# Attention: the block's normalisation on GpSimd, its second scaling on ScalarE, the means in two buffers

**Profile.** The page is one execution under the profiler, slowest core; times in us unless marked ns, Lnnn a source line. Parts: engine busy times, 40 slices in busy tenths (PEclk is TensorE's granted clock), DMA queues, the critical chain, the costliest instruction groups (busy, mean ns, idle before and its releaser), DMA issues.

```text
span 1845.1 us, 57161 instructions
## 1 busy us (share of the span) xinstructions
PE 1615.5 (88%) x21680; PEld 1439.4 (78%) x21680; DVE 1729.1 (94%) x6772; ACT 886.3 (48%) x2032; POOL 351.8 (19%) x304
## 2 busy tenths in 40 slices
PE   3899988898999999978888589989999899989987
PEld 1788877787878887877888468878888788878887
DVE  5999999999999999978887699999999999999995
ACT  4444445544455554325766444444444455545531
POOL 3111111111111111036665211110111111111100
PEclk8999999999999999999999889999999999999999
DMA  5111111111111000110000011111111100111111
GB/s 159 25 24 25 25 26 25 26 25 26 25 26 25 13 17 22 25 24 1 0 0 1 1 25 30 30 31 32 31 31 31 31 21 18 27 29 31 31 31 36
DMA packets 34120, 48.92 MB, mean 27 GB/s; under 512 B 4528, under 2 KB 14896, under 8 KB 33712
## 3 DMA queue, kind: packets, MB, share of 16 engines
q1 hardware_dynamic: 33840, 45.11, 10.1%
HBM read 7.34 MB, written 4.19 MB: 6 GB/s over the span
## 4 chain that ended last, share of the span: by engine, by line
DVE 65%; PE 13%; issue 12%; ACT 3%; DMA 2%; SPq 2%; POOL 1%; DVEq 1%; ACTq 0%; POOLq 0%
DVE sg L1058 11%; DVE hot_b L1047 8%; DVE idx_y L941 6%; DVE top_y L938 5%; DVE cand_x L938 4%; DVE pos L960 4%; DVE idx_x L941 4%; PE acc L633 4%; DVE vw L1032 3%; PE gate L619 2%; DVE score L957 2%; PE gate L353 2%; DVE hot_a L1024 2%; DMA vbd<-vw 2%; SPq L541 1%
## 5 line engine op out<-in xcount | busy, mean ns | idle before, releaser
L633 PE MATMUL acc<-upw,sg 128*128 128x128 f32 x4096 | 481.3, 276 | 6.9 <-DVE sg L1058 6.6
L633 PEld LDWEIGHTS acc<-upw,sg 128*128 128x128 f32 x4096 | 468.5, 192 | 10.6 <-DVE sg L1058 10.1
L752 ACT ACTIVATE sg<-stream 128x512 f32<-128x512 f32 x512 | 302.8, 598 | 280.4 <-PE stream L597 254.3
L619 PE MATMUL gate<-vbd,hot_b 128*128 128x64 f16 x8192 | 287.3, 200 | 110.0 <-DMA vbd<-vw 76.6
L619 PEld LDWEIGHTS gate<-vbd,hot_b 128*128 128x128 f16 x8192 | 278.1, 102 | 130.6 <-issue 60.6
L595 PE MATMUL stream<-xs,down 128*128 128x128 f16 x2048 | 354.5, 220 | 4.2 <-ACT sim L746 1.0
L596 PE MATMUL stream<-xs,down 128*128 128x128 f16 x2048 | 354.1, 220 | 0.0
L597 PE MATMUL stream<-xs,down 128*128 128x128 f16 x2048 | 354.0, 220 | 0.0
L1058 DVE TENSOR_TENSOR sg<-sg,gate 128x1024 f32<-128x1024 f32 x256 | 300.4, 1216 | 21.9 <-PE gate L619 21.8
L1047 DVE TENSOR_TENSOR hot_b<-iota_b,b 128x4096 f16<-128x4096 f16 x128 | 289.5, 2283 | 0.0
L744 ACT COPY cand_x<-stream 128x64 f32<-128x64 f32 x128 | 26.7, 209 | 446.2 <-DVE idx_y L941 297.5
(11 more groups left out here) (148 smaller groups left out, 2751.4 us busy)
## 6 DMA issues: line engine op xcount, KB each, us to landing
vbd<-vw SPq DMA_DIRECT2D x128, 192.0 KB, 3.7
vbd<-vw SPq DMA_DIRECT2D x128, 64.0 KB, 2.0
out<-x_all SPq DMA_DIRECT2D x16, 256.0 KB, 3.6
sg<-down_t SPq DMA_DIRECT2D x1, 1024.0 KB, 7.6
x_all<-x SPq DMA_DIRECT2D x1, 512.0 KB, 4.2
sg<-w_gu_t SPq DMA_DIRECT2D x1, 256.0 KB, 5.1
w_qkv<-w_qkv_t SPq DMA_DIRECT2D x1, 192.0 KB, 3.3
sg<-w_queries SPq DMA_DIRECT2D x1, 128.0 KB, 4.0
```

What stands on the lines that cost most here:

```text
L619: mm = pe.matmul(o, hot_b[:, t % 2, g, :], vbd[:, t, :, g, part, :], start=(part == 0), stop=(part == 1))
L633: mm = pe.matmul(acc[:, t, :], sg[:, t % 2, a, :], upw[:, a, :], start=False, stop=(a == NA - 1))
L752: act.activation(sg[:, t % 2, 4 * j:4 * j + 4, :].rearrange("p a t -> p (a t)"), stream[:, bank(f"down {t}", j), :], ACT.Silu).then_inc(dn ...
```

**Starting point.**

| what | value |
|---|---|
| time, median of 3 (range) | 1848.37 us (1847.74 to 1849.23) |
| profiled execution: its time, its span | 1846.85 us, 1845.1 us |
| busy: TensorE, VectorE, ScalarE, GpSimd | 88%, 94%, 48%, 19% of the span |
| q, k and v matmuls of the first and of the last block begin (line 353) | 818.4 us; the last of them at 1011.2 us |
| normalisation on VectorE (line 471), second scaling on GpSimd (line 439) | 4 x 0.46 us and 1.04 us a block |
| copy of h_t on ScalarE (line 398); four scaled activations of 128x128 (line 413) | 0.58 us; 1.16 us |
| reciprocal on VectorE (line 511) | 3.35 us a block |
| granted TensorE clock, two stretches of q, k and v matmuls: 879.85 to 884.50, 893.30 to 896.30 | 0.63, 1.00 |

**Task.**

```python
x = L0_attn_x                                     # 8 x 1024 x 128, f32
x = x + 0.5 * ffn(layernorm(x))
x = x + attn(layernorm(x))                        # the change acts here
x = x + 0.5 * ffn(layernorm(x))

def attn(x, w_qkv, w_swiglu, w_out):
    q, k, v = split(rms_norm(x) @ w_qkv.T, 3)
    q, k = rms_norm(q), rms_norm(k)
    w = exp(k); kv = w * v
    w, kv = cumsum(w, axis=1), cumsum(kv, axis=1)
    y = sigmoid(q) * kv / (w + 1e-6)
    u, g = split(y @ w_swiglu.T, 2)
    return x + (u * silu(g)) @ w_out.T
```

**Modification.** GpSimd makes `xn` in two steps, a subtraction of the mean and a multiplication by the first scale, behind its power for the norms of q and k. ScalarE makes `z_buf` in four activations, between the squares and the copy of h_t. The means and variances get two buffers, as they are read an iteration later. The residual add of `xn` on GpSimd goes to the end of its list.

```diff
+        mva = sb("mva", [P, 2, TPB, 2])
+        xc_d = sem("xc_d")
...
                     act.activation(squares, banks[:, 0:2, :].rearrange("p c f -> p (c f)"), ACT.Square).then_inc(sq_d, 1)
+                if has(2):
+                    act.wait_ge(xm_d, i + 3)
+                    wait(act, zt_mm, i + 2)
+                    for t in range(TPB):
+                        ins = act.activation(z_buf[:, t, :], xn[:, t, :], ACT.Copy, scale=r12[:, 1, t:t + 1])
+                    ins.then_inc(z_d, 1)
                 if has(-2):
                     act.wait_ge(ht_mm, i - 1)
                     act.copy(h_t, turned).then_inc(ht_out, 1)
...
-                if has(2):
-                    pool.wait_ge(xm_d, i + 3)
-                    wait(pool, zt_mm, i + 2)
-                    pool.tensor_tensor(z_buf, xn[:], r12[:, 1, :, None].broadcast_to([P, TPB, P]), ALU.mult).then_inc(z_d, 1)
                 if has(1):
                     pool.wait_ge(ss_d, 2 * i + 4)
                     wait(pool, eq_d, 5 * i + 4)
                     pool.tensor_tensor(rqk[:], ssq[:], mhalf[:], ALU.pow).then_inc(rqk_d, 1)
+                if has(2):
+                    wait(pool, z_d, i + 2)
+                    wait(pool, xs_d, i + 2)
+                    pool.wait_ge(mstat_d, 12 * i + 32)
+                if has(1):
                     pool.wait_ge(rqk_d, i + 2)
                     pool.tensor_tensor(nrq[:], rqk[:, 0:TPB], minus[:], ALU.mult).then_inc(nrq_d, 1)
                 if has(2):
-                    xv = x_all[:, bass.ds((i + 2) * TPB, TPB), :]
-                    pool.tensor_tensor(xv, xv, xn[:], ALU.add).then_inc(xs_d, 1)
+                    wide = [P, TPB, P]
+                    pool.tensor_tensor(xn[:], x_all[:, bass.ds((i + 2) * TPB, TPB), :],
+                                       mva[:, odd, :, 0:1].broadcast_to(wide), ALU.subtract).then_inc(xc_d, 1)
+                    pool.wait_ge(r12_d, i + 3)
+                    pool.wait_ge(xc_d, i + 3)
+                    pool.tensor_tensor(xn[:], xn[:], r12[:, 0, :, None].broadcast_to(wide), ALU.mult).then_inc(xm_d, 1)
                 if has(3):
                     pool.wait_ge(mstat_d, 12 * i + 48)
                     wait(pool, z_d, i + 3)
+                    if has(2):
+                        pool.wait_ge(xm_d, i + 3)
                     pool.tensor_tensor(r12[:].rearrange("p c t -> p (c t)"), ve2[:].rearrange("p c t -> p (c t)"), mhalf[:],
                                        ALU.pow).then_inc(r12_d, 1)
+                elif has(2):
+                    pool.wait_ge(xm_d, i + 3)
+                if has(2):
+                    xv = x_all[:, bass.ds((i + 2) * TPB, TPB), :]
+                    pool.tensor_tensor(xv, xv, xn[:], ALU.add).then_inc(xs_d, 1)
...
-                if has(2):
-                    m = i + 2
-                    dve.wait_ge(r12_d, m + 1)
-                    wait(dve, xs_d, m)
-                    for t in range(TPB):
-                        ins = dve.tensor_scalar(xn[:, t, :], x_all[:, m * TPB + t, :], mv[:, t, 0:1],
-                                                r12[:, 0, t:t + 1], ALU.subtract, ALU.mult)
-                    ins.then_inc(xm_d, 1)
                 if has(3):
                     m = i + 3
                     wait(dve, r12_d, m)
+                    wait(dve, xc_d, m - 1)
+                    mv = mva[:, 1 - odd]
```

**Forecast.** A ring through ScalarE, GpSimd, TensorE and VectorE was to bound the attention blocks: 12 x 6.1 + 6 = 79 us more, perhaps some 10 us from the low clock. Predicted 1929 us, 1908 to 1952 with 8 chances in 10.

**Outcome.** Change in run time: +5.2%.

The changed kernel takes 1945.43 us (1943.74 to 1947.16) against 1848.05 us (1846.03 to 1849.23) of the kernel before: 97 us more, a ratio of 1.0523, 95% interval [1.0503, 1.0544]. Its profiled execution has a span of 1941.8 us.

A forecast was written before the change was run, and what follows sets the result against it.

The forecast's parts named there:

- What came back: VectorE, attention stage: without the four normalising instructions (about 1.5 us), at most 1.1 us returns in half of the blocks.
- From the end of the power to TensorE's restart: Attention block: normalising, scaling, copy of h_t, output matmuls, 5.50 us to restart and hand-overs take some 11.1 us, not 4.4.
- A spread of the low clock: TensorE: more idle time may spread the low clock (0.63 in one slow block's stretch) and add some 10 us.
- ring: Attention: ScalarE, behind the squares, waits for GpSimd's normalised block, made after the power that needs those squares; full in 12 blocks.
- two kinds of block: Attention: slow blocks, where VectorE reached its reduction 1.07 us after the squares, lose 6.7 us; the others about 5.5.
- The distance of 13.4 us from block to block: Attention stage before the change: one block was said to follow another in about 13.4 us.
- The three blocks before these twelve: Attention: three earlier blocks lack the output matmul and lose about 2 us each, 6 us in the sum.
- The way to the other side: Exponentials and residual add fall into overlooked slack, only VectorE's 1.1 us in half of 14 blocks counts: 1841 us; faster 0.02.

**Why the prediction was right, and where a term was off.**

**The main cause.** It was forecast that ScalarE would wait, between the squares and the copy of h_t, for a block that GpSimd normalises only after its power, and that the power itself waits for the squares. That is the cause, and the order is what makes it one: with GpSimd's two normalising instructions put ahead of the power, and nothing else changed, the kernel took 1854.16 us in place of 1945.43; 91 of the 97 us were gone. The moved work itself is not the cause of these 91 us.

**How it reaches the end.** Output matmuls, residual add, reciprocal and TensorE's restart were forecast to hang behind the copy of h_t. The trace shows this chain without a gap above some 0.2 us, 19.56 us a block, with waits of 5.92 us on ScalarE, 6.85 us on TensorE and 7.63 us on VectorE. With the copy of h_t put ahead of the scaling the kernel took 1903.06 us, so this branch bears 42 us of the loss. What was left there is a second branch, the copy of y_t, also behind the scaling, with the matmuls behind it; TensorE waited 3.5 to 4.1 us a block for it.

**What came back.** At most 1.1 us in half of the blocks was counted for the four normalising instructions taken from VectorE. Nothing of it is to be seen: VectorE became 23 us less busy and waited longer for others.

**The terms.** From the end of the power to TensorE's restart 11.1 us were forecast; 12.12 us were measured. The output matmuls account for the difference: counted with 1.06 us, they took 2.08 us. They come after 6.5 to 6.9 us of idle time and run at half the clock (granted 0.50). A spread of the low clock was named as a possible addition of 10 us. On the output matmuls it came to 12 blocks at 1.02 us, about 12 us; against that, the q, k and v matmuls of four of these blocks had taken 4.2 to 4.6 us in place of 2.92 before the change and took it no longer, about 6 us. In the twelve blocks whose ring holds the output matmuls, 6.1 us a block were forecast, 73 us; from 12.84 us (857.40 to 1011.49, before) to 19.56 us (873.37 to 1108.04, after) it is 6.7 us, 81 us in all. Its split over two kinds of block, 6.7 us for the slow and 5.5 us for the other, came out the other way: the blocks that stood 13.9 to 14.4 us apart before, those with the low clock, grew by 5.0 to 5.7 us, and those that stood 11.5 to 11.9 us apart by 7.7 to 8.5 us. The distance of 13.4 us from block to block that was named before the change is nearer to a slow block than to the mean of 12.84; the sum does not use it.

**The step that was mis-sized.** The three blocks before these twelve were given about 2 us each. They lost 15.7 us (821.58 to 873.37 after, 821.35 to 857.40 before): 6.7, 3.8 and 5.3 us. The first of them overlaps the end of the feed-forward stage, and there TensorE's list has the transposes of the scaled block ahead of that stage's last matmuls. The timeline of the changed kernel shows both:

```profile
829.70 1.12 PE L332 MATMUL stream<-ident,sim 128*128 128x128 f32 x4 [8.15 <-ACT sim L402]
830.61 1.06 PE L644 MATMUL acc<-wdn,act_g 128*128 128x128 f32 x4
...
836.02 0.69 DVE L1077 SCALAR_TENSOR_TENSOR x_all<-acc,x_all 128x512 f32<-128x512 f32 x1 [11.96 <-PE acc L647]
```

TensorE idles 8.15 us for the scaled block, and the feed-forward stage's last residual add, which VectorE must do before it goes on with the attention, begins at 836.02. In the kernel before it began here:

```profile
825.81 0.69 DVE L1063 SCALAR_TENSOR_TENSOR x_all<-acc,x_all 128x512 f32<-128x512 f32 x1 [1.98 <-PE acc L633]
```

In the second, TensorE waited 5.03 us for the scaled block, and its restart then 2.07 us for ScalarE's copy of z_t. In the third, it waited 4.71 us for the copy of y_t, which too stands behind the scaling, and the two sets of matmuls behind it ran at a granted clock of 0.50 (866.75 to 870.17) and took 1.91 us each where they took about 1.1 us before:

```profile
865.88 1.09 PE L332 MATMUL stream<-ident,sim 128*128 128x128 f32 x4 [4.71 <-ACT sg L409]
```

The forecast gave these blocks 2 us each without terms, only saying that they lack the output matmul, and did not look at what stands behind the transposes. The sum was 79 us where the squares show 96: 10 of the missing 17 us belong to these three blocks, 7 to the other twelve. The forecast of 1929 us lay 16 us low, and inside its range of 1908 to 1952 because that left room above the sum.

**The way to the other side.** A faster kernel, 1841 us, was to come out only if slack took up the ring. There was none: in the twelve blocks the squares stand 19.07 to 19.98 us apart, where they stood 11.49 to 14.37 us apart before.

**The two halves.** The scaling alone on ScalarE took 1847.78 us, the normalisation alone on GpSimd 1890.5 us. About 56 of the 97 us arise only when both are there. With the scaling left on GpSimd only TensorE waits for the late block (2.6 to 3.3 us in most blocks); with the scaling on ScalarE the late block stops not just its own transposes but everything that ScalarE has to do after it.

**What to carry to other kernels.**

Before work moves to an idle engine, draw its place in that engine's in-order list and ask what the instruction ahead of it waits for, and what stands behind its consumer. An engine with room can still close a ring through three others; and GpSimd, 19% busy over the whole kernel, was 61% busy in the stage where the work went (116.0 of the 190.1 us between the first and the last squares), so the share to read is that of the stage. Where the order is at fault, moving two instructions up can be worth more than moving the work back: here 91 us of 97. The Trainium skill's Perfetto Trace Analysis, Identifying the Most-Contended Engine, advises to work first on the engine with the highest occupancy. VectorE was that with 94% of the span; in the attention stage it stood level with TensorE (157.1 and 156.8 of 190.1 us), and relieving it by 23 us bought nothing, since a chain and not one engine set the time.

**What the runs showed of the hardware.**

Where GpSimd normalised ahead of the power, the block no longer hung on the power and the normalising instructions had left VectorE, yet with 1854.16 us the kernel was 5 us slower than the kernel before. One thing in that kernel's timeline is that VectorE was not relieved; it shows in VectorE's small instructions on 4 elements:

```profile
907.82 1.00 DVE L496 TENSOR_SCALAR ve<-mva 128x4 f32<-128x4 f32 x1
908.85 0.18 DVE L498 RECIPROCAL ve<-ve 128x4 f32<-128x4 f32 x1
909.07 0.93 DVE L500 TENSOR_TENSOR ve<-ve,mva 128x4 f32<-128x4 f32 x1
910.03 0.17 DVE L502 TENSOR_SCALAR ve<-ve 128x4 f32<-128x4 f32 x1
```

The first takes 1.00 us and ends at 908.82, the third 0.93 us and ends at 910.00. GpSimd's subtraction runs from 907.75 to 908.79, its multiplication from 908.94 to 909.98: both small instructions start just after one of them and end just after it. In the changed kernel the same two run while GpSimd does not normalise:

```profile
912.22 0.17 DVE L498 TENSOR_SCALAR ve<-mva 128x4 f32<-128x4 f32 x1
912.42 0.18 DVE L500 RECIPROCAL ve<-ve 128x4 f32<-128x4 f32 x1
912.63 0.16 DVE L502 TENSOR_TENSOR ve<-ve,mva 128x4 f32<-128x4 f32 x1
```

So about 0.8 us is lost twice a block (from 850 to 1010 us the two take 0.88 and 0.91 us in the mean), as much as the four instructions of 1.5 us that left VectorE. The Trainium skill, SBUF — State Buffer, Who interferes with whom, says that VectorE and GpSimd share a pair of ports, and that an instruction of VectorE that needs it while GpSimd holds it blocks until that instruction is over. The pattern of ends agrees with it (1.00 and 0.93 us against 0.17 and 0.16). But this loss is not seen to set the time of a block, for VectorE stands idle a little later, for the output matmuls. A row of the same block, and the sum of such waits from 873 to 1000 us:

```profile
913.15 0.69 DVE L520 TENSOR_TENSOR x_all<-x_all,acc 128x512 f32 x1 [0.81 <-PE acc L368]
```

```profile
DVE x_all L520 <- PE acc L368: 8.6, 10, 0.9
```

The kernel before has no such wait there. The output matmuls come late because the copy of h_t still stands behind the scaling, and the scaling behind the normalised block. This points to the order on ScalarE for the remaining 5 us; no run isolated it.

TensorE's low clock moved, and it grew. Two stretches, from the first to the last of the squares, before and after the change (the granted clock is the third number from the end):

```profile
821.35:1011.49 190.14, 156.75 (x1282) 153.87 (x1281) 157.13 (x339) 121.68 (x244) 115.95 (x118) 0.94 0.00 0
821.58:1108.04 286.46, 182.76 (x1282) 178.62 (x1283) 138.18 (x282) 139.84 (x305) 132.23 (x134) 0.79 0.00 0
```

Before, it fell on the q, k and v matmuls of some blocks (0.63 in one such stretch), where 24 of them took 4.57 us in place of 2.92. After, these ran at 1.00 in each of the last twelve blocks, and the output matmuls behind the longest idle time got 0.50. With the normalisation put ahead of the power the mean was 0.99, and all the q, k and v matmuls of the last twelve blocks ran at 1.00, about 6 us less in all than before; that kernel's 1854.16 us already have this gain in them.
